# Two self-attentions: values in 32-column strips between the scores, keys masked straight from PSUM, the tail in token halves; one copy moved to ScalarE

## The diff under test

The keys' and queries' products are made in halves of 256 tokens. Each half of the keys goes straight from PSUM to the four masked copies, with the bias and the mask in one instruction each: the first half on VectorE, the second on ScalarE (with a bias already masked, M_KB). The queries are split in the same way. The fourfold copy xrep and the plain copy in mix are gone. A batch's values are four matmuls, each with the same 32 token columns as weights and 32 of the 128 value columns as moving data, written to another strip of 32 partitions; the values of 8, 4 and 4 batches follow the scores of head groups 0, 1 and 2. The first self-attention's mask matmuls, which stood behind the queries before too, now have the wait for the last key conversion. In the tail VectorE, TensorE and ScalarE work on tokens 0 to 255 and 256 to 511 in turn. The base copy goes from GpSimd to ScalarE, behind the first self-attention's last copy.

```diff
@@ GpSimd
-            pool.wait_ge(s["ld_w1"], 16)
-            pool.tensor_copy(base_1.rearrange("p c f i -> p c (f i)"), w1[:, 0:FF].rearrange("p (q c) -> p c q", c=FC))\
-                .then_inc(s["base_ok"], 1)
@@ ScalarE, self_attention(k)
-                act.wait_ge(s["qk_ps"], 2 * k + 2)
-                affine(qTs[:, :], PS[:, 4, :], bias=col(K_Q1) if k else 0.0).then_inc(s["q_ev"], 1)
-                act.wait_ge(s["k_plain"], k + 1)
-                affine(kexp[:, 2, :], mix[:, :], scale=hm[:, 2:3]).then_inc(s["k_eva"], 1)
+                act.wait_ge(s["qk_ps"], 4 * k + 2)
+                for h in range(4):
+                    affine(kexp[:, h, 256:512], PS[:, K_BANK[1], 0:256], scale=hm[:, h:h + 1], bias=s1(M_KB + h) if k else 0.0)\
+                        .then_inc(s["k_eva"], 1)
+                act.wait_ge(s["qk_ps"], 4 * k + 4)
+                affine(qTs[:, 256:512], PS[:, Q_BANK[1], 0:256], bias=col(K_Q1) if k else 0.0).then_inc(s["q_ev"], 1)
...
-                for h in range(4):
-                    head_values(0, h)
+                head_values(0, 0)
+                head_values(0, 1)
                 exponentials(0)
+                head_values(0, 2)
+                head_values(0, 3)
                 exponentials(1)
                 head_values(1, 0)
                 exponentials(2)
                 head_values(1, 1)
+                head_values(1, 2)
                 exponentials(3)
-                head_values(1, 2)
                 head_values(1, 3)
...
-                act.wait_ge(s["ot_ps"], k + 1)
-                affine(xT[:, :], PS[:, 6, :], bias=col(K_V1) if k else 0.0).then_inc(s["ot_ev"], 1)
+                for a in range(2):
+                    act.wait_ge(s["ot_ps"], 2 * k + a + 1)
+                    affine(xT[:, 256 * a:256 * a + 256], PS[:, OT_BANK[a], 0:256], bias=col(K_V1) if k else 0.0)\
+                        .then_inc(s["ot_ev"], 1)
+                if k == 0:
+                    act.wait_ge(s["ld_w1"], 16)
+                    nc.scalar.copy(base_1.rearrange("p c f i -> p c (f i)"), w1[:, 0:FF].rearrange("p (q c) -> p c q", c=FC))\
+                        .then_inc(s["base_ok"], 1)
@@ VectorE, self_attention(k)
-                dve.wait_ge(s["xt_ev"], (1, 4)[k])
-                V.tensor_copy(xrep.rearrange("p (b h q) -> p b h q", b=B, h=4),
-                              xT[:, :].rearrange("p (b q) -> p b q", q=S).unsqueeze(2).broadcast_to([128, B, 4, S]))\
-                    .then_inc(s["xrep_ok"], 1)
-                dve.wait_ge(s["qk_ps"], 2 * k + 1)
-                V.tensor_scalar(mix[:, :], PS[:, 5, :], col(K_K1) if k else s1(M_Z4), None, ALU.add)\
-                    .then_inc(s["k_plain"], 1)
-                dve.wait_ge(s["k_plain"], k + 1)
-                for h in (0, 1, 3):
-                    V.tensor_scalar(kexp[:, h, :], mix[:, :], hm[:, h:h + 1], None, ALU.mult).then_inc(s["k_evd"], 1)
+                dve.wait_ge(s["qk_ps"], 4 * k + 1)
+                for h in range(4):
+                    V.tensor_scalar(kexp[:, h, 0:256], PS[:, K_BANK[0], 0:256], col(K_K1) if k else s1(M_Z4), hm[:, h:h + 1],
+                                    ALU.add, ALU.mult).then_inc(s["k_evd"], 1)
+                dve.wait_ge(s["qk_ps"], 4 * k + 3)
+                V.tensor_scalar(qTs[:, 0:256], PS[:, Q_BANK[0], 0:256], col(K_Q1) if k else s1(M_Z4), None, ALU.add)\
+                    .then_inc(s["q_evd"], 1)
...
-                dve.wait_ge(s["sa_pv"], k + 1)
...
+                for a in range(2):
+                    dve.wait_ge(s["sa_pv"], 2 * k + a + 1)
+                    rd = s1(M_RD64 + 32 * a, 32).rearrange("p (g h) -> p g h", h=4)
+                    link(V.reciprocal(rd, pv[a][:, :, 32:36]))
+                    V.tensor_tensor(tmp[:, 2 * a:2 * a + 2, :].rearrange("p t (r h d) -> p (t r) h d", r=R, h=4),
+                                    pv[a][:, :, 0:32].rearrange("p g (h d) -> p g h d", h=4),
+                                    rd.unsqueeze(3).broadcast_to([128, 8, 4, HD]), ALU.mult).then_inc(s["sa_o"], 1)
@@ TensorE, self_attention(k)
-                mm(PS[:, 5, :], A(kk), xT[:, :]).then_inc(s["qk_ps"], 1)
-                mm(PS[:, 4, :], A(q), xT[:, :]).then_inc(s["qk_ps"], 1)
+                for w, banks in ((kk, K_BANK), (q, Q_BANK)):
+                    for a in range(2):
+                        mm(PS[:, banks[a], 0:256], A(w), xT[:, 256 * a:256 * a + 256]).then_inc(s["qk_ps"], 1)
+
+                def values(quarter):
+
+                    v_of = A(v).rearrange("p (r h d) -> p h r d", r=R, h=4)
+                    for b in range(4 * quarter, 4 * quarter + 4):
+                        for h in range(4):
+                            last = mm(PS[32 * h:32 * h + 32, V_BANK[b // 8], 32 * (b % 8):32 * (b % 8) + 32], xT[:, 32 * b:32 * b + 32], v_of[:, h])
+                    if quarter % 2:
+                        last.then_inc(s["v_ps"], 1)
...
-                    for b in range(8 * (1 - half), 8 * (2 - half)):
-                        last = mm(PS[:, 4 + b // 4, tile(b % 4)],
-                                  xrep[:, tile(b)], A(v))
-                    last.then_inc(s["v_ps"], 1)
-
-                pe.wait_ge(s["xrep_ok"], k + 1)
-                values(0)
-                pe.wait_ge(s["q_ev"], k + 1)
-                pe.wait_ge(s["k_evd"], 3 * k + 3)
-                pe.wait_ge(s["k_eva"], k + 1)
                 for r in range(R):
                     for b in range(B):
+                        if r == 0 and b == 0:
+                            pe.wait_ge(s["q_evd"], k + 1)
+                            pe.wait_ge(s["k_evd"], 4 * k + 4)
+                        if r == 0 and b == 8:
+                            pe.wait_ge(s["q_ev"], k + 1)
+                            pe.wait_ge(s["k_eva"], 4 * k + 4)
...
                     last.then_inc(s["sa_ps"], 1)
-                values(1)
+                    for quarter in ((0, 1), (2,), (3,), ())[r]:
+                        values(quarter)
...
+                for a in range(2):
+                    pe.wait_ge(s["sa_o"], 2 * k + a + 1)
+                    for t in (2 * a, 2 * a + 1):
+                        last = nc.tensor.transpose(PS[:, OT_BANK[a], tile(t % 2)], tmp[:, t, :], ident)
+                    last.then_inc(s["ot_ps"], 1)
```

More of the change, by code:

```diff
@@ L136, in perceiver @@
         wt = w1[:, FF + 2048:FF + 4096].rearrange("p (r n) -> p r n", r=4)
-        xrep = w1[:, FF + 2048:FF + 4096]
         osum = w1[:, FF + 2048:FF + 3072].rearrange("p (v n) -> p v n", v=2)
@@ L175, in perceiver @@
         M_SAM = 256
+        M_KB = 404
         M_BND = 320
@@ L213, in perceiver @@
         QUANT_DVE = tuple(tuple(c for c in range(NCH) if c not in QUANT_POOL[i] + QUANT_ACT[i]) for i in range(3))
-        P_BANK = (4, 6)
+        P_BANK, K_BANK, Q_BANK, V_BANK, OT_BANK = (4, 6), (5, 4), (6, 7), (5, 7), (7, 6)
         PAIR_ORDER = (0, 2, 1, 3)
@@ L255, in perceiver @@
                  "kv_off_ps", "kv_mm", "kv_ev", "sc_ps", "sc_max", "sc_exp", "sc_tp", "sc_tev", "sc_teva", "pv_ps", "pv_read",
-                 "f1_in", "f1_tp", "f1_qT", "f1_ps", "f1_max", "f1_ev", "f2_qd", "f2_qa", "f2_ps", "x_up", "x_tile", "x_done", "k_plain",
-                 "xt_ps", "xt_ev", "xrep_ok", "qk_ps", "q_ev", "k_evd", "k_eva", "v_ps", "v_ev", "vones", "sa_ps", "sa_sub", "sa_exp",
+                 "f1_in", "f1_tp", "f1_qT", "f1_ps", "f1_max", "f1_ev", "f2_qd", "f2_qa", "f2_ps", "x_up", "x_tile", "x_done",
+                 "xt_ps", "xt_ev", "qk_ps", "q_ev", "q_evd", "k_evd", "k_eva", "v_ps", "v_ev", "vones", "sa_ps", "sa_sub", "sa_exp",
                  "sa_tp", "sa_tevd", "sa_teva", "sa_pv", "sa_o", "ot_ps", "ot_ev", "wo_ps",
@@ L341, in _ @@
             copy_keys(1)
-            sp.wait_ge(s["sa_pv"], 1)
+            sp.wait_ge(s["sa_pv"], 2)
             sp.wait_ge(s["relaid_w1"], RELAID_W1)
@@ L592, in self_attention @@
             def self_attention(k):
-                act.wait_ge(s["qk_ps"], 2 * k + 2)
-                affine(qTs[:, :], PS[:, 4, :], bias=col(K_Q1) if k else 0.0).then_inc(s["q_ev"], 1)
-                act.wait_ge(s["k_plain"], k + 1)
-                affine(kexp[:, 2, :], mix[:, :], scale=hm[:, 2:3]).then_inc(s["k_eva"], 1)
+                act.wait_ge(s["qk_ps"], 4 * k + 2)
[4 more added lines that the diff above has]
+                affine(qTs[:, 256:512], PS[:, Q_BANK[1], 0:256], bias=col(K_Q1) if k else 0.0).then_inc(s["q_ev"], 1)
                 def head_values(half, h):
                     act.wait_ge(s["v_ps"], 2 * k + half + 1)
[L600 to L603, removed]
+                    src = PS[:, V_BANK[half], 0:256].rearrange("p (b r d) -> p b r d", b=8, r=R)
+                    affine(vexp[:, 8 * half:8 * half + 8, :, 8 * h:8 * h + 8], src, scale=rm[:, h:h + 1]).then_inc(s["v_ev"], 1)
                 def exponentials(r):
@@ L913, in key_bound @@
                     V.tensor_scalar(s1(M_G1S), col(K_G1), 1.0 / S, None, ALU.mult)
```

(32 more changed lines are left out.)

## The computation

```python
# first: 16 query heads of 8, keys and values in 4 groups; second: 16 heads, biases bq, bk, bv
scores = jnp.einsum('bhqd,bhkd->bhqk', q, k) / sqrt(8)       # per batch, 32 x 32 per head
scores = where(causal_mask, -1e12, scores)                   # first one: + triu * -1e9
probs  = softmax(scores, axis=-1)
attn   = jnp.einsum('bhqk,bhkd->bhqd', probs, v).reshape(bs, seq, 128)
return attn @ Wm + bm
```

## Where the time went without the edit

| | |
|---|---|
| time, median of 3 | 304.24 us (303.93 to 304.67) |
| profiled execution | 304.37 us, span 302.6 us |
| TensorE matmul busy | 241.1 us (80%) |
| VectorE busy | 231.2 us (76%) |
| ScalarE busy | 179.8 us (59%) |
| GpSimd busy | 75.2 us (25%) |
| the chain that ended last, by engine | PE 43%, DVE 38%, ACT 8%, issue 4%, POOL 4%, DMA 1% |

### Its profile

How to read it: one execution, slowest core, us unless ns; L and a number is a source line. 1 busy time by engine, 2 the same in 40 slices (tenths; PEclk the granted TensorE clock), 3 DMA queues, 4 the chain that set the end, 5 groups by cost and what they waited for, 6 DMA issues and landing times.

```text
span 302.6 us, 8408 instructions
## 1 busy us (share of the span) xinstructions
PE 241.1 (80%) x3397; PEld 160.2 (53%) x3398; DVE 231.2 (76%) x560; ACT 179.8 (59%) x319; POOL 75.2 (25%) x246
## 2 busy tenths in 40 slices
PE   0157878797978888977999998857999999849845
PEld 0112322453634347866787887633676767635733
DVE  4896999897897999675566866597799989176854
ACT  2863989695564675454835680593776767603710
POOL 4022415090000011004000000606565656211001
PEclk9999999799999999999999999995899999977985
DMA  6999943515660297999500000000000000000001
GB/s 164 267 359 210 176 42 1 3 24 95 99 104 4 56 216 158 200 227 394 198 12 2 2 0 4 0 4 0 4 3 4 3 5 2 6 0 0 4 2 35
DMA packets 46016, 23.39 MB, mean 77 GB/s; under 512 B 41861, under 2 KB 43405, under 8 KB 44822
## 3 DMA queue, kind: packets, MB, share of 16 engines
q1 hardware_dynamic: 45975, 22.81, 36.6%
HBM read 16.06 MB, written 4.74 MB: 69 GB/s over the span
## 4 chain that ended last, share of the span: by engine, by line
PE 43%; DVE 38%; ACT 8%; issue 4%; POOL 4%; DMA 1%; POOLq 0%; DVEq 0%; ACTq 0%
PE PS L1269 39%; ACT big L478 4%; DVE big L941 3%; DVE sm L880 3%; DVE sm L817 3%; DVE yq L950 3%; POOL rstd L373 3%; DVE w L1055 2%; DVE sm L1211 2%; DVE sm L1054 2%; PE PS L1397 1%; DVE tern L829 1%; DVE w L1059 1%; DVE bn L743 1%; DMA x<-x_in 1%
## 5 line engine op out<-in xcount | busy, mean ns | idle before, releaser
L1211 DVE TENSOR_REDUCE sm<-PS 128x1 f32<-128x512 f32 x64 | 41.8, 685 | 6.6 <-PE PS L1269 5.9
L373 POOL TENSOR_TENSOR rstd<-veps,mhalf 128x1 f32<-128x1 f32 x24 | 12.6, 552 | 118.9 <-DVE veps L752 118.9
L721 ACT ACTIVATE yq<-PS,sm 128x512 f32<-128x512 f32 x44 | 28.4, 685 | 14.5 <-PE PS L1269 14.5
L1269 PE MATMUL PS<-big,yq 96*128 96x512 f16 x64 | 26.7, 421 | 3.6 <-ACT yq L478 3.3
L478 ACT ACTIVATE big<-PS,cols,sm 128x512 f32<-128x512 f32 (+1 forms) x32 | 27.0, 892 | 2.3 <-PE PS L1269 2.0
L1269 PE MATMUL PS<-yq,big 99*128 99x128 f16 x256 | 26.0, 228 | 1.9 <-POOL yq L435 1.6
L1269 PEld LDWEIGHTS PS<-yq,big 99*128 99x128 f16 x256 | 19.5, 101 | 11.0 <-POOL yq L435 3.4
L1269 PE MATMUL PS<-yq,tern 128*128 128x512 f16 (+1 forms) x48 | 20.1, 419 | 3.2 <-ACT big L478 1.6
L880 DVE TENSOR_REDUCE sm<-big 128x1 f32<-128x512 f32 x32 | 20.2, 680 | 2.4 <-ACT big L478 1.7
L435 POOL COPY yq<-w 3x128 f16<-3x128 f16 x64 | 18.4, 287 | 10.5 <-DVE w L1217 7.4
L1269 PE MATMUL PS<-noff,tern 128*128 128x512 bf16 (+1 forms) x48 | 19.6, 408 | 0.0
(11 more groups left out here) (286 smaller groups left out, 594.1 us busy)
## 6 DMA issues: line engine op xcount, KB each, us to landing
big<-yq SPq DMA_DIRECT2D x24, 256.0 KB, 5.0
cx<-ctx_in SPq DMA_DIRECT2D x8, 384.0 KB, 9.3
yq<-w_mix SPq DMA_DIRECT2D x1, 2304.0 KB, 11.2
w_mix<-w_in SPq DMA_DIRECT2D x1, 2048.0 KB
w_mix<-w_in SPq DMA_DIRECT2D x16, 128.0 KB, 3.0
w<-w_mix SPq DMA_DIRECT2D x1, 2048.0 KB, 8.9
wa<-wa_in SPq DMA_DIRECT2D x1, 1156.0 KB, 17.2
sa<-wx_in SPq DMA_DIRECT2D x1, 768.0 KB, 12.9
```

Of the source, the lines that this page charges most:

```text
L373: pool.tensor_tensor(rstd[:, t:t + 1], veps[:, t:t + 1], mhalf[:, t:t + 1], ALU.pow)\
L721: nc.scalar.activation(pt(i), PS[:, ST_BANK[i % 2], :], ACT.Exp, scale=s1(M_ES))\
L1211: V.tensor_reduce(s1(M_MX + i % 8), PS[:, S_BANK[i % 3], :], AX, ALU.max, negate=True)\
L1269: return nc.tensor.matmul(o, lhsT, rhs, start=start, stop=stop, **kw)
```

## On the chip

New time over old: 1.0296, so slower.

The changed kernel took 313.73 us (median of 4, 312.07 to 315.38), the kernel before 304.46 us (303.93 to 305.31): ratio 1.0296, 95% interval 1.0256 to 1.0336. The forecast was 300.2 us. The profiled execution after took 313.11 us. All ratios here compare fast executions; the only slow ones were two (312.33 and 314.57 us) of the ten in the run with the strips taken back, whose median of 306.09 us is that of all ten and would be 305.81 us without them.

A forecast was written before the change was run, and what follows sets the result against it. The prediction took one serial chain in each of two self-attentions as the bound: fronts 0.9 + 1.6, middles -0.6, tails 1.4 + 1.1 make 4.4 us saved, less 0.4 us for a late load, giving 300.2 us, range 298.8 to 302.0 us.

The forecast's parts named there:

- VectorE sets the pace in the middle; 0.3 us loss in each attention: Middle of each self-attention: VectorE's work is unchanged; strips plus next scores take 1.5 us against its 1.3 us round.
- The price of a strip: Values in the middle: strips cost like the 32-column products, 1.26 us for 96 instructions, so 32 matmuls take 0.85 us.
- the forecast's 1.5 us: Middle of each attention: 32 strip matmuls at 0.85 us together with head group 1's scores, on TensorE.
- The rival named in the prediction: Strips over 80 ns a matmul hold VectorE up 3 us per attention; late load; 306 us; slower by over 0.2%: 0.04.
- 0.9 us saved in the second front and 1.6 us in the first.: From xT to the first head group's scores, 4.95 and 5.65 us before; four mask matmuls stay in the first.
- the parts of the term: Front afterwards: half the keys 0.75 us, four ScalarE masks 4 x 0.39 us, queries 0.4 us, scores about 0.8 us.
- The tail gives 1.4 us in the second attention and 1.1 us in the first.: Reciprocal to first residual addition, 3.37 us: halves bring the last addition earlier; context values on TensorE limit the first.
- The loss by a late weight load: Weight load behind the first attention, among busy DMA engines, may land no earlier; priced at 0.4 us.

## Review

### Why the prediction was wrong

**The main cause.** Each attention's values became 64 small products (32 columns of weights, 32 of data each) in place of 16 full-width ones; with two matmuls and two weight loads for each f32 product that makes 128 and 128 instead of 32 and 32 before. TensorE gets its instructions in blocks of 256 (packets of 16 KB; the places of the waits are 256 instructions apart). At full clock a matmul and its load took 11 ns in the strips, 14 ns in the products and 31 ns in the scores, and TensorE came to the end of a block before the next had arrived: it stood still for 1.97 us in the second group's scores and for 1.93 us in the products of the first self-attention. In the first of these waits the granted clock fell to 0.50, for 10 us. First maxima to first reciprocal went from 8.76 to 17.09 us. With the strips taken back and everything else of the change kept, the gaps and the fall of the clock in that stretch were gone and the kernel took 306.1 us instead of 313.7; with the strips alone put into the kernel before it took 312.4 us instead of 304.7. Of the added 8.3 us, 4.2 us are waits for instructions (1.97 + 0.31 + 1.93). The rest is an estimate from stretches at full clock in other runs: half the clock cost about 3.8 us (the rounds took 2.50 instead of 1.70 us without the wait, 2.48 and 2.58 instead of 1.39 us, and the part from the last maxima to the reciprocal 5.3 us without its wait, instead of 4.6 us with dummy matmuls holding the clock), which leaves 0.3 us for the pace of the strips themselves.

**"VectorE sets the pace in the middle; 0.3 us loss in each attention."** This is the step that failed. The price of a strip was near: 32 products took 0.7 us, forecast 0.85 us; the scores of the group behind them took 1.0 us where the forecast's 1.5 us left 0.65 us, and the round was 1.70 us at full clock. By the estimate above the strips' own pace cost the forecast 0.3 us. What the sum had no term for is that the instructions must also be delivered, and the clock held. It was +8.3 us in the first attention and +2.6 us in the second, where a gap of only 0.26 us came up but the clock was 0.50 for the last 7 us before the reciprocal. The rival named in the prediction, strips of over 80 ns a matmul, had the right direction and the wrong mechanism: the strips took 22 ns by that reckoning (0.70 us for 32).

**That the waits are for instructions** is shown by three things. First, a 16 KB instruction packet begins within 1.2 us of each gap's start, and TensorE resumes 2.3 to 2.5 us after the packet began, in all eleven gaps over 1 us that the self-attentions of six kernels showed, whether the DMA engines were busy or idle. Second, 204 more instructions at the program's start moved both gaps by 52 instructions (256 less 204), and 160 instructions that do nothing moved the first gap to just behind the twelfth instruction of the third group's scores, 96 (256 less 160) behind its old place, and took the one in the products away. Third, counted over the traces, all eleven stand at places a multiple of 256 instructions apart. The kernel with the 160 idle instructions was 3.7 us shorter from the first key product to the end, though it had no work less; the padding cost 3.2 us of that at the start.

**A slow delivery is not what made them.** The two blocks ahead of the two large waits were worked off in 5.1 and 5.9 us, over twice the 2.3 to 2.5 us from a packet's start to TensorE's going on. The packets for the next blocks began late: TensorE had 0.45 and 0.38 us of work left when they did. With the strips taken back the first of them began as late (5.3 us after the key product began, against 5.2 us), but TensorE began the last instruction of its block 3.7 us after that instead of 0.2 us, and did not wait. In the kernel before, a block's end in the midst of the first attention's scores passed without a wait too; the packet had begun 5.4 us earlier. So the strips did harm by bringing TensorE to a block's end too soon after the packet had begun. What decides when a packet is asked for, no run shows.

The Trainium skill (Runtime: NRT & Kernel Launch, Instruction fetch mechanics) says that code comes in 16 KiB blocks of 256 instructions over a DMA queue of its own, and calls the cost of a block boundary "mostly hidden". Size and distance agree with the trace; the cost does not: a boundary cost up to 3.4 us in a run of short matmuls with strips, and nothing where the kernel before crossed one in its short matmuls. Here the measurement decides.

**"0.9 us saved in the second front and 1.6 us in the first."** The first was right: 5.68 to 4.20 us. The second did not come: 4.98 to 5.16 us. Keys and queries ran mostly at half clock, which ended 2.5 us after the key product began against 0.3 us in the kernel before. In the one profile in which it ended after 0.3 us again (dummy matmuls in the second attention alone), the same front took 4.43 us, a gain of 0.55 us. The term was oversized by 0.35 us and hung on the clock. Nor do the parts of the term add up to it: 0.75, 4 x 0.39, 0.4 and 0.8 us make 3.5 us, and against 4.95 and 5.65 us that is a gain of 1.4 and 2.1 us. In the first attention the mask matmuls may stand for the 0.5 us that the forecast took off; in the second nothing does.

**"The tail gives 1.4 us in the second attention and 1.1 us in the first."** With the strips taken back, the stretch behind the first attention's reciprocal was 1.28 us shorter (11.99 to 10.71 us), somewhat over the forecast; in the changed kernel it was 0.29 us shorter, with the clock at 0.50 from 141.5 to 144.9 us. With strips and the clock full there (the kernel with dummy matmuls in both attentions) it was 10.71 us again. In the second attention the last residual addition came 0.87 us earlier after the reciprocal (4.48 to 3.61 us) and the end 0.91 us, against 1.4; this term was oversized by half a microsecond. The loss by a late weight load, priced at 0.4 us, did not show: no engine waited for a transfer from there to the second attention's front in the run with the strips taken back.

**Why even without strips nothing was won.** With the strips taken back the kernel was as fast as the one before (ratio 1.002, 0.9994 to 1.0047). Its gains, 1.5 us in the first front, 1.3 and 0.9 us in the tails, were given back in the middles: full-width values between the groups made each round 2.1 instead of 1.33 us, 2.4 and 2.5 us in all.

### What to carry to other kernels

Count instructions as well as their durations: before a full-width product is split into four strips, look at how many hundred short TensorE instructions then stand without a wait between them. Every 256 of them a block ends, and from the start of its packet the next one needed 2.3 to 2.5 us here. It is not enough that 256 instructions take longer than that (they took 5.1 and 5.9 us): look up in a profile when the packets begin, and how much work is left then. A piece of a chain called "issue" of 2 us in the middle of a run of equal matmuls, with a packet of the instruction queue beside it, is the sign; padding that moves it shows it. When an engine off the pace gets cheaper work in smaller pieces, check that it stays off the pace.

### What the runs showed of the hardware that was not expected

- A matmul with 32 weight columns and 32 data columns, dealt over four array strips, came every 10.9 ns at full clock (64 records, two for each f32 product, in 0.70 us).
- A wait for instructions took up to 3.4 us, and two equal ones (1.97 and 1.93 us) came at a DMA share of 1.03 and of 0.01; the packets themselves took 0.9 us, and the blocks ahead of the waits were worked off in 5.1 and 5.9 us, so the wait is read as a block asked for late, not carried slowly.
- A satisfied semaphore wait on TensorE took 0.10 us (160 instructions in 16.5 us), and a matmul of 5 columns in f32 with a full 128 x 128 weight load 0.21 us a record. Neither is free padding.
- Dummy matmuls among the strips went with a clock of 1.00 through the second attention's middle in two profiles of two; without them it fell to 0.50 there in three of three kernels with strips in the changed places, with no wait over 0.4 us. In the first attention, where waits of 1.21 and 1.59 us stood among the dummies, it fell all the same.
